# A recommender tower: four 1000-row fields are looked up by TensorE with one-hot ids, and ScalarE issues the DRAM round trip

## What was changed

Fields 21, 23, 25 and 27, which have 1,000 rows each, are no longer gathered. Their tables lie in SBUF as 125 x 128 (125 groups of 8 rows of 16 elements). For every tile one DMA spreads the tile's 4 x 128 ids over all partitions (it is started a tile and a chunk before they are taken), ScalarE takes the distance of each id from the middle of each partition's group, VectorE compares it with 4 to get a one-hot matrix, TensorE multiplies that by the tables (four 125x128x128 products into `turn_bank`), and VectorE multiplies by a one-hot of the id's lowest three bits and sums over the 8 rows into `emb`. The DMA write of `rows` to DRAM and the read into `x0t` are now issued by ScalarE: the write straight behind the last quarter of `repeat_rows`, the read in the chunk behind it.

```diff
+READ_AT = 3
...
-GATHERED = FIELDS * 16
+LOOKED = (21, 23, 25, 27)
+LOOKS, LOOK_STEP = len(LOOKED), 2
+LOW = 8
+HIGH = 1000 // LOW
+GATHERS = [f for f in range(FIELDS) if f not in LOOKED]
+GATHERED = len(GATHERS) * 16
+DISTANCE_AT, HOT_AT = 1, 5
+LOOK_AT, CHOOSE_AT = 1, 5
...
+        looked_sb = sb("looked_sb", [HIGH, LOOKS, LOW * DIM])
+        high_sb = sb("high_sb", [P, 1])
+        low_sb = sb("low_sb", [P, LOW], I32)
+        low_ids = sb("low_ids", [P, TILES, LOOKS], I32)
+        low_hot = sb("low_hot", [P, TILES, LOOKS, LOW])
+        wide_ids = sb("wide_ids", [P, 2, LOOKS * TILE], I32)
+        distance = sb("distance", [P, LOOKS * TILE], BF16)
+        high_hot = sb("high_hot", [P, LOOKS * TILE])
+        chosen = sb("chosen", [P, LOOKS, LOW, DIM])
...
+        look_ps = turn_bank[:, :].rearrange("p (f c) -> p f c", f=LOOKS)
...
+            def load_wide(tile, t):
+                at_least(sp, distance_done, tile - 1)
+                sp.dma_start(wide_ids[:, t, :], looked_ids[bass.ds(tile, 1)].to_broadcast([P, LOOKS * TILE])
+                             ).then_inc(wide_loaded[t], 16)
+            load_wide(0, 0)
+            sp.dma_start(high_sb[:, :], high_const).then_inc(look_loaded, 16)
+            sp.dma_start(low_sb[:, :], low_const).then_inc(look_loaded, 16)
+            sp.dma_start(looked_sb[:, :, :], looked_tables).then_inc(look_loaded, 16)
+            load_wide(1, 1)
...
-            def write_rows(tile):
-                sp.wait_ge(rows_done, QUARTERS * (tile + 1))
-                sp.dma_start(turned_rows[bass.ds(tile, 1)].rearrange("o b d m -> (o b) d m"),
-                             rows[:, :, 0, :]).then_inc(x0t_written, 16)
-            def read_rows(tile):
-                sp.wait_ge(x0t_written, 16 * (tile + 1))
-                at_least(sp, diag_done, HALF_SAMPLES * tile)
-                sp.dma_start(x0t[:, :, :], turned_rows[bass.ds(tile, 1)].rearrange(
-                    "o (j b) d m -> (o b d) j m", b=SUB_SAMPLES)).then_inc(x0t_loaded, 16)
-            write_rows(0)
             rotate(0, 0)
-            read_rows(0)
             rotate(0, 1)
             def superblock(s):
                 start = isinstance(s, int) and s == 0
                 for k in chunk_range(s):
-                    new_rows = k % TILE_CHUNKS == 3 and not (is_last(s) and k >= TILE_CHUNKS)
-                    if new_rows:
-                        write_rows(2 * s + k // TILE_CHUNKS + 1)
+                    if k % TILE_CHUNKS == 2 and not is_last(s):
+                        load_wide(2 * s + k // TILE_CHUNKS + 2, k // TILE_CHUNKS)
                     for ahead in rotated(k, start, is_last(s)):
                         rotate(s, k + ahead)
-                    if new_rows:
-                        read_rows(2 * s + k // TILE_CHUNKS + 1)
                 if not start:
                     store_y(s - 1)
...
-                for f in range(FIELDS):
+                for f in GATHERS:
                     pool.indirect_dma_start(
...
+            def take_distance(tile, t):
+                act.wait_ge(wide_loaded[t], 8 * (tile - t) + 16)
+                at_least(act, high_done, tile)
+                nc.scalar.activation(distance[:, :], wide_ids[:, t, :], ACT.Abs, bias=high_sb[:, :]
+                                     ).then_inc(distance_done, 1)
             def repeat_rows(s, b, t, quarter):
                 act.wait_ge(gathered[b][t], GATHERED // 2 * (s - b) + GATHERED)
+                act.wait_ge(looked_done, 2 * s + t + 1)
                 at_least(act, turned, QUARTERS * (2 * s + t - 1) + quarter + 1)
@@ -334,6 +363,20 @@
                 by_dim = emb[:, b, t, :].rearrange("p (m d) -> p d m", d=DIM)[:, quarter * TURN:(quarter + 1) * TURN]
                 nc.scalar.copy(rows[:, quarter * TURN:(quarter + 1) * TURN],
                                by_dim.unsqueeze(2).to_broadcast([P, TURN, PARTS, FIELDS])).then_inc(rows_done, 1)
...
+            def write_rows(tile):
+                act.wait_ge(rows_done, QUARTERS * (tile + 1))
+                act.dma_start(turned_rows[bass.ds(tile, 1)].rearrange("o b d m -> (o b) d m"),
+                              rows[:, :, 0, :]).then_inc(x0t_written, 16)
+            def read_rows(tile):
+                act.wait_ge(x0t_written, 16 * (tile + 1))
+                at_least(act, diag_done, HALF_SAMPLES * tile)
+                act.dma_start(x0t[:, :, :], turned_rows[bass.ds(tile, 1)].rearrange(
+                    "o (j b) d m -> (o b d) j m", b=SUB_SAMPLES)).then_inc(x0t_loaded, 16)
...
                         quarter = taken(k, g, first, is_last(s))
                         if quarter is not None:
                             repeat_rows(s_t, b_t, t, quarter)
+                            if quarter == QUARTERS - 1:
+                                write_rows(2 * s_t + t)
+                        if k % TILE_CHUNKS == 3 and g == READ_AT and not (is_last(s) and k >= TILE_CHUNKS):
+                            read_rows(2 * s_t + t)
                         if g == MOMENTS_AT and before:
                             for r in range(MOM_ROUNDS):
                                 store_moments(c - 1, k1, r)
+                        if k % TILE_CHUNKS == 0 and g == DISTANCE_AT and looks_ahead(s, k):
+                            take_distance(2 * s + k // TILE_CHUNKS + 1, (k // TILE_CHUNKS + 1) % 2)
                         if k % TILE_CHUNKS == 0 and DIAGONAL_AT <= g and not (is_last(s) and k == CHUNKS):
                             fill_diagonal(2 * s + k // TILE_CHUNKS, g - DIAGONAL_AT)
...
+            act.wait_ge(look_loaded, 48)
+            take_distance(0, 0)
...
+            write_rows(0)
...
+            read_rows(0)
...
+            def make_high(tile):
+                dve.wait_ge(distance_done, tile + 1)
+                at_least(dve, look_sum, tile)
+                nc.vector.tensor_scalar(high_hot[:, :], distance[:, :], LOW / 2, None, ALU.is_lt).then_inc(high_done, 1)
+            def choose(tile, b, t):
+                dve.wait_ge(look_sum, tile + 1)
+                at_least(dve, looked_done, tile)
+                shape = [P, LOOKS, LOW, DIM]
+                nc.vector.tensor_tensor(
+                    chosen[:, :, :, :], look_ps.rearrange("p f (x d) -> p f x d", d=DIM),
+                    low_hot[:, bass.ds(tile, 1)].rearrange("p o f x -> p (o f) x").unsqueeze(3).to_broadcast(shape), ALU.mult,
+                ).then_inc(chosen_done, 1)
+                dve.wait_ge(chosen_done, tile + 1)
+                at_least(dve, rows_done, QUARTERS * tile)
+                by_field = emb[:, b, t, :].rearrange("p (m d) -> p m d", d=DIM)
+                nc.vector.tensor_reduce(by_field[:, LOOKED[0]:LOOKED[-1] + 1:LOOK_STEP],
+                                        chosen[:, :, :, :].rearrange("p f x d -> p f d x"),
+                                        mybir.AxisListType.X, ALU.add).then_inc(looked_done, 1)
...
+            make_high(0)
+            dve.wait_ge(low_ready, 2)
+            choose(0, 0, 0)
...
-            over_superblocks(dve, superblock)
+                        if k % TILE_CHUNKS == 0 and g == HOT_AT and looks_ahead(s, k):
+                            make_high(tile)
+                        if k % TILE_CHUNKS == 1 and g == CHOOSE_AT and looks_ahead(s, k):
+                            choose(tile, (b + (k // TILE_CHUNKS + 1) // 2) % 2, t)
+            over_pairs(dve, superblock)
...
+            def look(tile):
+                pe.wait_ge(high_done, tile + 1)
+                for f in range(LOOKS):
+                    last = mm(look_ps[:, f, :], high_hot[:HIGH, f * TILE:(f + 1) * TILE], looked_sb[:, f, :],
+                              start=True, stop=True)
+                last.then_inc(look_sum, 1)
...
+            pe.wait_ge(look_loaded, 48)
+            look(0)
...
+            pe.wait_ge(chosen_done, 1)
...
-                if quarter == 0 and k >= TILE_CHUNKS:
-                    at_least(pe, hid1_done, 4 * s)
+                if quarter == 0:
+                    pe.wait_ge(chosen_done, tile + 1)
                 turn(tile, quarter, turn_ps)
...
                         cin1(c, k, g)
+                        if k % TILE_CHUNKS == 1 and g == LOOK_AT and looks_ahead(s, k):
+                            if k >= TILE_CHUNKS:
+                                at_least(pe, hid1_done, 4 * s)
+                            look(2 * s + k // TILE_CHUNKS + 1)
...
+        "looked_ids": a["ids"].reshape(-1, TILE, FIELDS)[:, :, LOOKED].transpose(0, 2, 1).reshape(TILES, LOOKS * TILE),
+        "looked_tables": np.stack([a[f"tbl_{f}"].reshape(HIGH, LOW * DIM) for f in LOOKED], axis=1),
...
+        "high_const": -(LOW * np.arange(P, dtype=np.float32)[:, None] + (LOW - 1) / 2),
+        "low_const": np.tile(np.arange(LOW, dtype=np.int32), (P, 1)),
```

(34 more changed lines are left out.)

## The program it belongs to

```python
e = jnp.stack([tbl_f[ids[:, f]] for f in range(39)], axis=1)      # 2048 x 39 x 16
X0 = Xi = e
for W in (W0, W1):                       # 1521 x 128, then 4992 x 128
    z = jnp.einsum('bmd,bnd->bdmn', X0, Xi).reshape(B, 16, -1)
    Xi = jnp.einsum('bdp,po->bod', z, W)
    res.append(Xi)
z = jnp.sum(jnp.concatenate(res, axis=1), axis=-1)                # 2048 x 256
h = jnp.concatenate([z, dense_ctx], axis=1)                       # 2048 x 272
h = jnp.maximum(h @ W_top1 + b_top1, 0.0)                         # 512
h = jnp.maximum(h @ W_top2 + b_top2, 0.0)                         # 256
y = h @ W_top3
```

## The kernel as it stood

| what | value |
|---|---|
| median of 3 runs | 922.16 us (916.79 to 922.66) |
| the profiled execution: its own time, and its span | 923.14 us, 921.3 us |
| mean granted TensorE clock | 0.952 of full speed |
| TensorE matmul busy | 769.3 us (83%), 6432 instructions |
| GpSimd busy | 629.0 us (68%), 628 instructions |
| VectorE busy | 316.5 us (34%) |
| ScalarE busy | 290.4 us (32%) |
| DMA queue of the gathers | 19,968 packets, 5.15 MB, 7.9% of 16 engines |

### One profiled run, no edit

One profiled execution on the slowest core, in us unless ns is written; L12 is line 12 of the kernel. 1 busy time (PEld: TensorE's weight loads), 2 busy tenths in 40 slices (PEclk: granted clock), 3 DMA queues, 4 the chain that ended last, 5 costly groups with the idle time before them and its releaser, 6 DMA issues.

```text
span 921.3 us, 17059 instructions
## 1 busy us (share of the span) xinstructions
PE 769.3 (83%) x6432; PEld 728.1 (79%) x6432; DVE 316.5 (34%) x452; ACT 290.4 (32%) x475; POOL 629.0 (68%) x628
## 2 busy tenths in 40 slices
PE   0018497988888998989979998989988998989998
PEld 0017386978888997989878997989888987989897
DVE  2005223433333343334423343434433342434320
ACT  2022222324333423234333424233343333242222
POOL 6777777777777777777777777777777777750000
PEclk9997777999999999999989999999999999999999
DMA  7235254352727263452717273543627272634400
GB/s 224 32 30 124 51 77 114 59 122 50 121 55 122 64 105 89 64 115 62 123 35 124 62 116 78 77 112 62 126 48 117 55 124 59 104 89 66 117 1 1
DMA packets 124676, 77.73 MB, mean 84 GB/s; under 512 B 86150, under 2 KB 96398, under 8 KB 124499
## 3 DMA queue, kind: packets, MB, share of 16 engines
q1 hardware_dynamic: 104674, 72.16, 36.1%
q0 software_dynamic: 19968, 5.15, 7.9%
HBM read 15.22 MB, written 5.12 MB: 22 GB/s over the span
## 4 chain that ended last, share of the span: by engine, by line
POOL 68%; issue 21%; PE 6%; SPq 2%; ACT 1%; DMA 1%; POOLq 0%; ACTq 0%
POOL emb L320 68%; PE cin_ps L545 2%; PE cin_ps L518 2%; SPq L249 2%; PE mom_ps L533 1%; DMA x0t<-turned_rows 0%; PE mom_ps L648 0%; PE turn_bank L568 0%; DMA ids_sb<-in_ids 0%; DMA emb<-in_tbl,ids_sb 0%; ACT moments L357 0%; ACT rows L335 0%; ACT diag L366 0%; PE turn_bank L575 0%; PE cin_ps L640 0%
## 5 line engine op out<-in xcount | busy, mean ns | idle before, releaser
L320 POOL DMA_INDIRECT emb<-in_tbl,ids_sb x624 | 628.8, 1008 | 193.3 <-issue 189.9
L518 PE MATMUL cin_ps<-w_sb,pairs 117*128 117x128 f32 (+1 forms) x3584 | 477.1, 282 | 29.3 <-ACT y_sb L396 15.3
L518 PEld LDWEIGHTS cin_ps<-w_sb,pairs 117*128 117x128 f32 (+1 forms) x3584 | 444.7, 198 | 39.2 <-issue 30.9
L475 DVE TENSOR_TENSOR pairs<-cols,slots 117x512 f32<-117x512 f32 (+1 forms) x256 | 177.1, 692 | 432.9 <-PE cin_ps L518 305.0
L545 PE MATMUL cin_ps<-moments,w_sb 128*128 128x128 f32 x1248 | 199.8, 285 | 0.0
L475 DVE TENSOR_TENSOR pairs<-slots 117x512 f32<-117x512 f32 x192 | 133.5, 697 | 127.4 <-PE cin_ps L518 125.0
L545 PEld LDWEIGHTS cin_ps<-moments,w_sb 128*128 128x128 f32 x1248 | 169.3, 198 | 9.0 <-issue 9.0
L533 PE MATMUL mom_ps<-diag,x_sb 64*128 64x160 f32 x1024 | 94.4, 328 | 44.7 <-ACT x_sb L351 44.7
L357 ACT COPY moments<-mom_ps 128x640 f32<-128x640 f32 x128 | 82.6, 695 | 132.0 <-PE mom_ps L533 129.5
L533 PEld LDWEIGHTS mom_ps<-diag,x_sb 64*128 64x128 f32 x1024 | 77.7, 200 | 53.8 <-issue 37.8
L335 ACT COPY rows<-emb 128x468 f32<-128x468 f32 x64 | 60.0, 991 | 174.7 <-DMA emb<-in_tbl,ids_sb 174.7
(11 more groups left out here) (41 smaller groups left out, 72.2 us busy)
## 6 DMA issues: line engine op xcount, KB each, us to landing
slots<-cols SPq DMA_DIRECT2D x704, 78.0 KB
emb<-in_tbl,ids_sb POOLq DMA_INDIRECT x624
turned_rows<-rows SPq DMA_DIRECT2D x16, 312.0 KB
x0t<-turned_rows SPq DMA_DIRECT2D x16, 312.0 KB
w_sb<-in_w SPq DMA_DIRECT2D x1, 2496.0 KB, 13.1
moments<-in_pair_w SPq DMA_DIRECT2D x1, 819.0 KB
top1a_sb<-in_w_top1a SPq DMA_DIRECT2D x1, 512.0 KB, 14.0
top_sb<-in_w_top SPq DMA_DIRECT2D x1, 512.0 KB, 14.0
```

The costliest lines, as they stand in the source:

```text
L320: pool.indirect_dma_start(out=emb[:, s % 2, t, f * DIM:(f + 1) * DIM], out_offset=None, in_=tables[f], in_offset=bass.IndirectOffsetOnAxis ...
L475: nc.vector.tensor_tensor(pairs[:r, nk % PAIR_BUFS, :], slot[a][:r], slot[b][:r], ALU.mult).then_inc(pairs_done, 1)
L518: last = mm(cin1_ps[k % 2][:, j * OUT:(j + 1) * OUT], pairs[:r, (GROUPS * k + g) % PAIR_BUFS, j * P:(j + 1) * P], w0_sb[:r, g, :], start=( ...
```

## Timing with the edit

New time over old: 0.951, so faster.

The changed kernel takes 876.58 us (median of 4 runs, 875.54 to 877.61) against 920.28 us for the kernel before (4 runs, 916.79 to 922.66): ratio 0.951, 95% interval 0.9471 to 0.9549. The profiled execution took 877.61 us, its span is 875.7 us.

The account below looks back on a forecast made before the run. The gathers bound the kernel before; with 35 a tile TensorE becomes the bound. Its first rows, second tile's wait, work, first products and remaining waits sum as 54 + 7 + 779 + 11 + 10 = 861 us, range 845 to 885.

Parts of the forecast that it names:

- the whole 84 us of the gathers: GpSimd: 64 gathers removed at 1.317 us each, 84.3 us, which by the gathers alone would give 838 us.
- TensorE's work: TensorE's busy time: 769 us before plus 15 us of new products, 784 us, less clock recovery, say 779 us.
- The first rows: TensorE's idle time at the start, for the first tile's rows: 5 us earlier than 58.9 us, 54 us.
- the second tile: TensorE's idle wait for the second tile's rows: 7 us, against 12.4 us before.
- the first products: TensorE's first wait for products: 11 us of idle time.
- the 10 us for the copy of the first layer and the wait for the superblock's result together: TensorE's waits on ScalarE's copy and the result: nearly gone, as gathers and DRAM round trip no longer hold ScalarE.
- the new work of ScalarE and VectorE beside the path: Lookup work on ScalarE and VectorE, claimed to add nothing to the path, since both engines are a third busy.
- The forecast's way to end slower: ScalarE-VectorE-TensorE hand-over once a tile: stalls of say 6 us a tile, 949 us; slower by over 1%: chance 0.03.

## Review

### Why the prediction was right, and where its sum was off

**The main cause.** The forecast was 861 us, between 845 and 885 us; the measured time is 876.58 us, 43.7 us less than before (ratio 0.951, 0.9471 to 0.9549). The gathers set the pace of the kernel before, and taking away 64 of them is what made it faster: with 35 gathers a tile and nothing in place of the four others the kernel took 880.5 us, and with the other half of the change alone (ScalarE issues the DRAM round trip, 39 gathers) 921.0 us, against 922.8 us for the kernel before beside them. With the lookups in their place the gain stands only because the round trip was moved too: with the round trip back on SyncE the changed kernel took 923.4 us.

**Why not the whole 84 us of the gathers.** The forecast said that at 35 gathers TensorE becomes the bound and takes back the rest. That held. A gather stayed at 1.31 us; ScalarE's waits for gathers fell from 16 tiles to the first five; the chain that ended last went from 68% GpSimd to 74% TensorE. With four more fields left out of the changed kernel it took 858.7 us: 17.9 us for 64 gathers, where gathers that still set the pace would have given 84 us.

**Where the sum was off.** TensorE's work was forecast at 779 us and was 770.8 us: 5 us were to come back from the clock, and up to 20 us did, since the work rose by only 1.5 us with 21.8 us of lookups in it. So this term was 8 us too high, and that hides a part of the miss in the idle time. The idle time was forecast at 54 + 7 + 11 + 10 = 82 us and was 104.9 us. Of these, 6.8 us lie in smaller waits, as many as before, which the forecast did not add up. The first rows (52.4 us against 54 us), the second tile (8.4 against 7 us) and the first products (14.2 against 11 us) were near. The step that failed is the 10 us for the copy of the first layer and the wait for the superblock's result together; they came to 5.4 + 17.7 = 23.1 us. The copy's waits came to 5.4 us. At the loop's turn, where TensorE waited 15.3 us in all for the result before, the forecast saw that wait nearly gone, since ScalarE no longer stands at the DRAM round trip. ScalarE's wait for the read did fall, from 89.8 us to 3.4 us. But TensorE idles at the five turns at which its loop starts again for 14.2 + 3.5 = 17.7 us all the same, now with no engine to wait for. There its instruction queue fetches code: 65 packets of 16 KB in the run, against 19 before. The branch back to the loop's start took 3.6 to 3.9 us at each of the five turns, against 0.21 to 0.23 us before. Behind each gap the granted clock is low. At the first of them it was 0.63 and 0.69 in the 5 us stretches from 275 to 285 us, between the levels 1.2 and 2.4 GHz, where TensorE had been idle from 273.7 to 277.3 us; before and behind it was 1.00. That is no new cost: behind the 2.9 us wait for the result at the same turn of the kernel before it was 0.66 (the row by itself).

```profile
270.00:275.00 5.00, 3.73 (x28) 2.71 (x26) 2.71 (x4) 3.41 (x6) 3.78 (x5) 1.00 0.42 115
275.00:280.00 5.00, 2.70 (x13) 2.73 (x14) 0.62 (x1) 0.00 (x0) 3.78 (x5) 0.63 0.34 75
280.00:285.00 5.00, 5.00 (x35) 4.88 (x36) 2.83 (x5) 0.00 (x0) 4.09 (x4) 0.69 0.09 7
285.00:290.00 5.00, 5.00 (x49) 4.83 (x46) 1.75 (x4) 2.17 (x3) 3.78 (x5) 1.00 0.32 76
```

```profile
300.00:305.00 5.00, 5.00 (x30) 4.88 (x31) 1.51 (x3) 0.36 (x1) 3.78 (x5) 0.66 0.33 87
```

(The columns are the stretch, busy us of TensorE, its weight loads, VectorE, ScalarE and GpSimd, the granted clock, the DMA share and GB/s.) In a kernel with 35 gathers and without lookups, whose loop was made longer by waits that are long satisfied, such a fetch came at every second turn. There TensorE went on 5.6 to 6.0 us behind the result, at the others 0.7 us behind it, and the kernel took 891.8 us in place of 880.5 us. So it is shown that the gaps are the fetches. What makes the loop be fetched anew is not shown. It was fetched with 1718, 1723 and 1742 instructions in a turn (with 1723 at every second turn only) and not with 1707, and moving the changed kernel's loop by 55 instructions left the fetches as they were (877.1 us). Nor was a changed kernel without fetches to be had, so the price of its five is not measured; the 17.7 us of gaps are all that its trace shows directly.

**What the forecast left out.** It put the new work of ScalarE and VectorE beside the path and gave the moved round trip almost nothing. The first holds only because the round trip was moved. With the lookups and with the round trip back on SyncE the kernel took 923.4 us, ratio 0.9997 (0.9967 to 1.0027): no gain at all. The forecast's way to end slower was that new hand-overs stall the in-order engines. A part of that is seen there: ScalarE waits 100.8 us for the read, and the lookup waits 11.5 us for ScalarE to empty the PSUM bank that it shares with the perceptron. More time goes at the loop's turns, where TensorE stands 39.1 + 2.8 = 41.9 us in all, against 17.7 us in the changed kernel. At one of them the result came 4.0 us after TensorE had run out of work, and the branch with its fetch added 4.1 us, a gap of 8.1 us. In the changed kernel the result is ready at 273.1 us, before TensorE has ended its work at 273.7 us, and only 3.6 us are left. The waits for the read do this only together with the lookups: with 35 gathers, no lookups and the round trip on SyncE ScalarE waited 89.6 us for the read, and the kernel took 880.5 us, with 16.4 us of gaps at the turns. Its branches took 1.1 us in all at the five turns, and 19.3 us with the lookups and the round trip on SyncE, so 18.2 us of the 25.5 us more at the turns are fetches. So the moved round trip is worth about 2 us (ratio 0.9976, 0.9952 to 0.9999) with 39 gathers, which hid it, and 47 us (923.4 less 876.6) with 35 gathers and the lookups. What it is worth with 35 gathers and no lookups was not measured.

**The price of the lookups.** They were forecast at 15 us, 0.12 us an instruction, and appear with 21.8 us, 0.17 us an instruction. At the full clock the eight of a tile pass in 1.06 us, which would be 17 us for 16 tiles. Those of the tile behind a loop's turn run at the low clock: 1.91 us for eight behind the first gap.

### What to carry to other kernels

Before adding work that crosses engines, follow the wait that the bound now hides: ScalarE's wait for the DRAM read cost next to nothing while gathers set the pace, and, once the lookups stood in the engines' order too, all of the gain. Price each half of a change both alone and with the other. Here moving the round trip alone gave 2 us, and removing the gathers without lookups gave 42 us. The lookups without the moved round trip gave nothing, which neither number foretells. And look at the instruction queues' packet counts when a wait's releaser turns from an engine to "issue" at the turn of a loop.

### What the runs showed of the hardware

- TensorE's code is fetched through a queue of its own, in packets of 16 KB. The branch that starts its loop again took 0.21 to 0.24 us without a fetch and 3.6 to 4.1 us with one, in the changed kernel and in the same with the round trip on SyncE; in a third kernel it took 5.0 to 5.4 us. A branch that is not taken took 0.08 us. The fetch is not overlapped with a wait that stands ahead of the branch: where the result was late by about 4 us and the loop was fetched, the gap was 8.1 us. The rule of the Trainium skill, "Runtime: NRT & Kernel Launch", section "Instruction fetch mechanics", that a branch can force a fetch before work goes on, agrees with these rows.
- The same loop may be fetched at every second turn only (gaps of 8.6, 7.4 and 7.4 us between ones of 2.2 to 2.5 us, with 1723 instructions in a turn).
- A gather of 128 rows costs GpSimd 1.30 to 1.32 us in all eleven kernels: 1.317 us before, 1.308 us after.
